# Three padded regions of a windowed attention share one product, and four images share each block of the later layers

## Chip, cores and metric

The kernel runs on one core of one Trainium2 chip. The metric is device time in microseconds (us); lower is better. PE is the matrix engine, PEld its weight loads, DVE the vector engine, ACT the scalar engine, POOL and SP the two others; a "q" behind a name is that engine's instruction queue.

## What is computed

Four images of 16x16 positions with 192 channels (1024 tokens, float32) pass six layers; 12 heads of 16 channels everywhere. Cut to what matters:

```
x = L0(x):  xn = LN(x); pad 16x16 to 28x28 with zeros; 4 windows of 14x14 per image
            qkv = xn @ Wqkv + b          # a padded position has q, k, v equal to the bias
            a = softmax(q k / 4 + rel_h + rel_w);  x += (a v) @ Wp + b  (real positions only)
            x += gelu(LN(x) @ W1 + b1) @ W2 + b2
x = x + L1(group_norm(x))                # global attention with relative positions, 256 keys
t = t + L2a(LN(t))                       # causal attention
t = t + L2f(LN(t))                       # rope attention (3 kv heads); then 16 experts, top 2
t = t + L3a(LN(t))                       # rope attention; h + silu(g W1) * (g W3) @ W2, 768 wide
t = t + L3f(LN(t))                       # shared expert + 8 experts, top 2; each 384 wide
```

An image's first window holds 14x14 real positions; the other three hold 14x2, 2x14 and 2x2 and are else padding.

## The kernel before, in words

Tokens lie in 8 tiles of 128, two tiles an image, four tiles a **pair** of images. The program is a row of 29 stages, each a block in which the five engines run their own instruction lists with semaphores, closed by a barrier of all engines (`stage`, L76 to L88). Dummy bfloat16 products (`fill`, L186 to L192) keep PE's granted clock up where PE has nothing to do. An fp32 product takes two PE instructions a chunk of 96 channels, so one dense product of 192 channels is four.

**Start.** `first_loads` (L243 to L274): SP loads the whole input and the constant blob, ACT two weights, DVE clears the PSUM banks and casts masks. `relative_setup` (L277 to L323): SP issues the other weights of the first layers (`start_loads`, the prefetches) and zeros 31 slot tiles in DRAM (L291); POOL sets ones and zeros (L297 to L304), DVE norms the first pair (`normalise`, L133 to L180), builds window tables (L920) and half of K's padding (L322), ACT the other half (L311).

**Layers 0 and 1.** `convolution_layers` (L924 to L1155) is one stage for both; the class `Relative` (L326 to L848) holds the steps and `late_and_main` interleaves them by hand. For a pair: PE turns the normed input (L400), ACT evacuates it (`act_input`, L630), POOL copies it into four padded windows per image (`pool_windows`, L742), PE makes queries and keys (`pe_queries`, `pe_keys`), DVE writes keys with their one-hot rows (`dve_keys`, L788), PE makes values of all windows from `xw`, 8 jobs of two half windows of 98 tokens (`pe_values`, L427 to L441), evacuated by ACT (`act_values`, L650). Then PE makes relative rows (`pe_relative_rows`, L455). SP moves row maxima into Q by DMA, four times a pair (`sp_max`, L724 to L731).

**Causal layers** (loop in `build`, L2243 to L2315). `causal_setup` (L1573 to L1616) is a stage of its own, with `fill` on PE. Then, once for each pair: `causal_project` (L1449 to L1570; xT evacuated at L1524, products through `dense`, L226), `attend` (L1217 to L1437: 24 units of an image, a tile and a pair of heads, with the mask added by a product at L1293; DVE norms behind it), and `route` (L1692 to L1760) in layer 2f or `feed_forward` (L1619 to L1689; products at L226 and L1683) in layer 3a. Both `route` stages of layer 3f stand behind layer 3a. The expert weights are loaded during the first projection; Q of layer 2f lies in the room of four experts that load later.

**Experts.** `sort_tokens` (L1775 to L1849) ranks the two picks of each token by expert into slots; in layer 2f POOL scatters 16 tiles of normed tokens to `slots_in` by indirect DMA (`scatter`, L1857 to L1862) under 260 fills. `experts` (L1906 to L2059) is a software pipeline (`pipeline`, L1884 to L1904: unrolled head and tail, a hardware loop between) of 31 slot tiles in either layer: SP loads a tile (L1933), PE turns it (L1959), makes gate and up (L1969), turns the hidden (L1978) and multiplies down (L1986), ACT evacuates y (L2019), SP stores it to `slots_out` (L1937); x and y have two buffers each. In layer 3f eight of the 31 tiles are the shared expert's, four ahead and four behind, POOL's scatter runs beside the first four, and at the end POOL gathers the picks (`gather`, L1865 to L1870), DVE sums them (`combine`, L1873 to L1881) and adds the shared part (L2049); the output is stored in a stage of its own (L2318 to L2324). For layer 2f the gather and the sum are in the `causal_setup` of layer 3a, under 240 fills.

The value jobs and the store are these lines:

```
        if self.windows:
            pe.wait_ge(self.xw_ready, ip + 1)
            for n in range(2):
                m, at = divmod((2 * j + n) * 98, WINDOWS * WN)
                ins = dense(nc, bank[0:98, n * C:(n + 1) * C], lambda k, r: w.xw[0:r, k, m, at:at + 98],
                            lambda k, r: w.wv[0:r, k, :], BIASED)
...
            def store(i, par, half):
                sp.wait_ge(y_out, i + 2)
                sp.dma_start(rows(env.slots_out, i), w.y[:, par, :]).then_inc(y_stored[par], 16)
```

Of the kernel before, what the change touches and what calls it, by code (L numbers as in the profile page):

```python
# [17 lines left out]
P = 128  # L18
# [19 lines left out]
assert SLOT_TILES == SORTED_TILES[8] + TILES  # L38

SHARED_FIRST = TILES // 2  # L40

WINDOW_BOX = [(0, 14, 0, 14), (0, 14, 14, 2), (14, 2, 0, 14), (14, 2, 14, 2)]
WINDOW_AT = [0, 196, 224, 252]

# [46 lines left out]
class Scratch:  # L91


    def __init__(self, sb):
        self.st = sb("norm_stats", [P, PT, 6])
        self.mv = sb("norm_mean_var", [P, PT, 2])
        self.v = sb("norm_v", [P, PT])
        self.a = sb("norm_a", [P, PT])
        self.w = sb("norm_w", [P, PT])
        self.y, self.y2 = sb("norm_rstd", [P, PT]), sb("norm_rstd_both", [P, PT])  # L100
# [32 lines left out]
def normalise_steps(nc, chain, s, dst, src, eps, centre, inner=None, tiles=(0, PT)):  # L133
# [24 lines left out]
    for t in range(*tiles):  # L158
        if centre:
            chain.free(nc.vector.tensor_scalar(dst[:, t, :], src[:, t, :], s.mv[:, t, 0:1], s.y[:, t:t + 1],  # L160
                                               ALU.subtract, ALU.mult))
        else:
            chain.free(nc.vector.tensor_scalar(dst[:, t, :], src[:, t, :], s.y[:, t:t + 1], None, ALU.mult))
        yield
# [10 lines left out]
def normalise(nc, chain, s, dst, src, eps, centre, inner=None, tiles=(0, PT)):  # L175
    for _ in normalise_steps(nc, chain, s, dst, src, eps, centre, inner, tiles):
        pass
    chain.wait()
# [16 lines left out]
def turn_second_image(nc, env, pe, src, turned, normed):  # L195

    banks, ident = env.banks, env.ident
    for c in range(2):
        for t in range(2):
            nc.tensor.transpose(banks[0:CH, c, t * P:(t + 1) * P], src[:, t, c * CH:(c + 1) * CH], ident[:, :])  # L200
    fill(nc, env, 20, 7)
    pe.wait_ge(normed, 1)
    for c in range(2):
        for t in range(2, PT):
            ins = nc.tensor.transpose(banks[0:CH, c, t * P:(t + 1) * P], src[:, t, c * CH:(c + 1) * CH], ident[:, :])
        ins.then_inc(turned, 1)


def turn_tiles(nc, banks, src, ident, turned, pe=None, tile_ready=None):


    for c in range(2):
        for t in range(PT):
            if c == 0 and tile_ready is not None:
                pe.wait_ge(tile_ready, t + 1)
            ins = nc.tensor.transpose(banks[0:CH, c, t * P:(t + 1) * P], src[:, t, c * CH:(c + 1) * CH], ident[:, :])
# [26 lines left out]
def first_loads(nc, env, d, w, blob):  # L243

    with stage(nc, env.names) as (block, sem):
        loaded, cast, cleared = sem("loaded"), sem("cast"), sem("cleared")

        @block.sync
        def _(sp):
            sp.dma_start(env.X[:], d["x"]).then_inc(loaded, 16)  # L250
            sp.dma_start(blob[:], d["small"]).then_inc(loaded, 16)
            for dst, src in w.loads[2:]:
                sp.dma_start(dst, src).then_inc(w.loaded, 16)
            sp.wait_ge(loaded, 32)

        @block.scalar
        def _(act):
            for dst, src in w.loads[0:2]:
                nc.scalar.dma_start(dst, src).then_inc(w.loaded, 16)

        @block.vector
        def _(dve):
# [4 lines left out]
            nc.vector.memset(env.ones16[:, :], 1.0).then_inc(cleared, 1)  # L267
            dve.wait_ge(loaded, 32)
# [4 lines left out]
            dve.wait_ge(cast, 3)  # L273
            dve.wait_ge(cleared, 4)  # L274


def relative_setup(nc, env, w, w1):  # L277

    with stage(nc, env.names) as (block, sem):
        loaded, steps, filled = w.loaded, sem("steps"), sem("filled")  # L280

        @block.sync
        def _(sp):
            start_loads(sp, w)
            for later in w.prefetch:

                for dst, src in later.loads:
                    sp.dma_start(dst, src).then_inc(later.loaded, 16)


            sp.dma_start(env.slots_in.rearrange("(t p) c -> p t c", p=P),  # L291
                         env.zeros[:, None, :].to_broadcast([P, SLOT_TILES, C])).then_inc(env.slots_zeroed, 16)

        @block.gpsimd
        def _(pool):
            chain = Chain(pool, filled)
            chain(nc.gpsimd.memset(w.V[:, :, :, HD:VW], 1.0))  # L297
            chain(nc.gpsimd.memset(w.xT[CH:CH + 1, 1, :], 1.0))
            chain(nc.gpsimd.memset(w.fxT[CH:CH + 1, 1, :], 1.0))
            chain(nc.gpsimd.memset(w.OT[CH:CH + 1, 1, :], 1.0))  # L300
            chain(nc.gpsimd.memset(w.xw[0:CH, :, :, :], 0.0))
            chain(nc.gpsimd.memset(w.xw[CH:CH + 1, 1, :, :], 1.0))
            chain(nc.gpsimd.memset(w1.V[:, :, :, HD:VW], 1.0))
            chain(nc.gpsimd.memset(w.rel_columns[:, :, :, HD:2 * HD], 0.0))  # L304

        @block.scalar
        def _(act):

            act.wait_ge(loaded, 16 * len(w.loads))
            for g in range(6):  # L310
                nc.scalar.activation(w.K[:, g, 1, :], w.hot[:, :], ACT.Identity, bias=w.kpad[:, g:g + 1])  # L311

        @block.vector
        def _(dve):
            chain = Chain(dve, steps)
# [2200 lines left out]
```

## Time and profile before

| | us |
|---|---|
| median of 3 runs (lowest to highest) | 1382.63 (1381.76 to 1388.01) |
| the profiled execution | 1377.92 |
| its span | 1376.1 |
| mean granted clock of PE (share of full speed) | 0.955 |
| busy: PE, DVE, ACT, POOL | 1214.7, 580.3, 392.4, 85.7 |

The span runs from the first to the last instruction of the profiled execution; the time of an execution lies 1.8 us above it. Times in a timeline count from the start of the span. A row of a timeline names the line, the tiles written and read, shapes and count, and in brackets how long the engine was idle before and what ended that.

### The profile page before, as it was taken

How to read it: one execution, taken by the hardware profiler on the slowest of the kernel's cores; microseconds unless marked ns; L12 is line 12 of the kernel's file. 1: busy time of each engine (PE TensorE's matmuls, PEld its weight loads, DVE VectorE, ACT ScalarE, POOL GpSimd, SP SyncE). 2: the span in 40 equal slices, each digit the busy share in tenths (PEclk: the TensorE clock that was granted, in tenths of full speed). 3: DMA queues.
4: the chain of work that ended last, by engine and by line, in shares of the span. 5: the costliest groups of instructions: out<-in, count | busy, mean ns of one | idle time of the engine just before them, and what ended most of it. 6: DMA issues, size and time to landing. Idle time of an engine off the chain costs nothing. (4 is left out here: it accounts for less than half of the span.)

```text
span 1376.1 us, 26986 instructions
## 1 busy us (share of the span) xinstructions
PE 1214.7 (88%) x10052; PEld 864.6 (63%) x10053; DVE 580.3 (42%) x1715; ACT 392.4 (29%) x939; POOL 85.7 (6%) x128
## 2 busy tenths in 40 slices
PE   1999999998987999998987999968989989889992
PEld 0677678675564767575665677746655756657771
DVE  5271344415361657575772122223753753312222
ACT  2223313322323535251430233301531531112230
POOL 2000000000000000000004000040000000130003
PEclk9999999989999999998997999989999999889996
DMA  9100000000000000670005011125500000121113
GB/s 231 64 3 3 0 2 4 1 2 2 1 2 1 1 1 2 131 214 1 1 2 141 24 49 49 43 56 135 156 1 0 1 1 1 33 67 46 52 43 100
DMA packets 32147, 57.27 MB, mean 42 GB/s; under 512 B 3557, under 2 KB 28870, under 8 KB 31018
## 3 DMA queue, kind: packets, MB, share of 16 engines
q1 hardware_dynamic: 28856, 48.47, 13.1%
q0 software_dynamic: 3072, 6.30, 1.5%
q8 instruction: 74, 1.21, 0.4%
q10 hardware_dynamic: 114, 1.04, 0.3%
q14 instruction: 31, 0.25, 0.1%
HBM read 41.83 MB, written 13.86 MB: 40 GB/s over the span
## 5 line engine op out<-in xcount | busy, mean ns | idle before, releaser
L192 PE MATMUL banks<-mask,ident 128*128 128x256 bf16 x1346 | 183.3, 295 | 35.9 <-issue 21.4
L192 PEld LDWEIGHTS banks<-mask,ident 128*128 128x128 bf16 x1346 | 139.0, 105 | 75.3 <-issue 49.8
L1969 PE MATMUL banks<-gu,sxT 96*128 x496 | 170.4, 486 | 1.1 <-ACT sxT L2005 0.6
L2031 DVE TENSOR_TENSOR h<-sg,banks 128x384 f32<-128x384 f32 x62 | 34.4, 554 | 250.0 <-ACT sg L2013 237.0
L226 PE MATMUL banks<-xT,weights 96*96 96x512 f32 (+3 forms) x288 | 132.6, 606 | 2.5 <-ACT xT L1524 1.7
L1356 ACT ACTIVATE work<-banks,nmax 128x128 f32<-128x128 f32 (+1 forms) x288 | 104.6, 418 | 97.0 <-DVE nmax L1395 96.7
L1969 PEld LDWEIGHTS banks<-gu,sxT 96*128 96x128 f32 x496 | 89.3, 190 | 51.0 <-issue 1.6
L1395 DVE TENSOR_REDUCE nmax<-banks 128x2 f32<-128x256 f32 (+1 forms) x144 | 80.0, 556 | 53.0 <-PE banks L1293 49.5
L226 PEld LDWEIGHTS banks<-xT,weights 96*96 96x96 f32 (+3 forms) x288 | 48.5, 175 | 65.7 <-issue 58.7
L1268 PE MATMUL banks<-K,Q 96*128 96x128 f32 (+1 forms) x384 | 78.5, 327 | 5.0 <-PEq L88 5.0
L569 PE MATMUL banks<-Q,K 64*98 64x196 f32 (+2 forms) x960 | 73.3, 291 | 9.6 <-ACT work L702 9.5
L702 ACT ACTIVATE work<-banks 98x1024 f32<-98x1024 f32 (+1 forms) x48 | 49.2, 1024 | 112.0 <-PE banks L569 112.0
L1404 DVE COPY work<-banks 128x256 f32<-128x256 f32 (+1 forms) x144 | 79.2, 550 | 1.0
L1986 PE MATMUL banks<-dn,ehT 128*128 x372 | 73.3, 334 | 6.4 <-issue 5.8
L569 PEld LDWEIGHTS banks<-Q,K 64*98 64x98 f32 (+1 forms) x960 | 62.2, 171 | 23.4 <-issue 22.4
L1304 PE MATMUL banks<-small,work 128*128 128x128 f32 x432 | 71.2, 274 | 0.5
L805 DVE TENSOR_REDUCE nmax<-banks 98x4 f32<-98x784 f32 (+1 forms) x48 | 52.6, 1099 | 42.8 <-PE banks L522 42.6
L2013 ACT ACTIVATE sg<-banks 128x384 f32<-128x384 f32 x62 | 30.4, 491 | 129.8 <-PE banks L1969 120.3
L1986 PEld LDWEIGHTS banks<-dn,ehT 128*128 128x128 f32 x372 | 60.6, 194 | 7.7 <-issue 7.7
L1268 PEld LDWEIGHTS banks<-K,Q 96*128 96x128 f32 x384 | 58.0, 190 | 8.7 <-issue 6.0
L1304 PEld LDWEIGHTS banks<-small,work 128*128 128x128 f32 x432 | 51.3, 141 | 8.0 <-ACT work L1356 2.2
L522 PE MATMUL banks<-K,Q 64*98 64x196 f32 (+1 forms) x384 | 47.9, 368 | 7.3 <-DVE nmax L805 7.0
(250 smaller groups left out, 1630.2 us busy)
## 6 DMA issues: line engine op xcount, KB each, us to landing
gu<-in_L2f_gu SPq DMA_DIRECT2D x1, 6912.0 KB
xin<-slots_in SPq DMA_DIRECT2D x62, 96.0 KB, 1.9
slots_out<-y SPq DMA_DIRECT2D x62, 96.0 KB
gu<-in_L3f_gu SPq DMA_DIRECT2D x1, 5184.0 KB
dn<-in_L2f_dn SPq DMA_DIRECT2D x1, 4608.0 KB
slots_in<-zeros SPq DMA_DIRECT2D x1, 2976.0 KB, 23.2
dn<-in_L3f_dn SPq DMA_DIRECT2D x1, 2592.0 KB
gu<-in_L2f_gu SPq DMA_DIRECT2D x1, 2304.0 KB
```

The costliest lines, as they stand in the source:

```text
L192: nc.tensor.matmul(env.banks[:, bank, first:first + 2 * P], env.ident16[:, :], env.mask16[:, :, :], start=True, stop=True)
L226: ins = nc.tensor.matmul(out, lhs(k, rows), rhs(k, rows), start=(k == 0), stop=(k == 1))
L569: ins = nc.tensor.matmul(self.env.banks[0:ck, 4 + hh, at:at + nq], k[r, k0:k0 + ck], q[r, q0:q0 + nq], start=True, stop=True)
L702: nc.scalar.activation(w.PT[0:ck, u % 3, :, :], self.env.banks[0:ck, 4:6, :], ACT.Exp).then_inc(self.exp_ready, 1)
L805: nc.vector.tensor_reduce(w.nmax[0:ck, b % 2, 0:2, :, g].rearrange("p t s -> p s t"), banks[0:ck, near[0]:near[0] + 2, 0:2 * keys].rearran ...
L1268: ins = nc.tensor.matmul(S(s)[r0:r0 + rn, hh, 0:lay.width(t)], lay.q(m, t, h, win), lay.k(m, t, h, win), start=(hh == 0 or kind != "causal ...
L1304: ins = nc.tensor.transpose(PTb(u)[0:ck, hh * lay.chunks(t) + c, 0:rows], w.Pr[0:rows, u % 3, hh, c * ck:(c + 1) * ck], ident[0:rows, 0:rows])
L1356: ins = nc.scalar.activation(w.Pr[0:rows, s % 3, hh, 0:lay.width(t)], S(s)[0:rows, hh, 0:lay.width(t)], ACT.Exp, bias=w.nmax[0:rows, s % 4 ...
L1395: nc.vector.tensor_reduce(w.nmax[0:rows, s % 4, :], S(s)[0:rows, :, 0:lay.width(t)], AX.X, ALU.max, negate=True).then_inc(max_ready, 1)
L1404: nc.vector.tensor_copy(w.PT[0:ck, u % 4, 0:n, 0:rows], PTb(u)[0:ck, 0:n, 0:rows]).then_inc(copied, 1)
L1969: ins = nc.tensor.matmul(banks[:, 2 + 2 * par + n, 0:EF], w.sxT[:, par, k, :], w.gu[:, bass.ds(e, 1), k, n * EF:(n + 1) * EF].rearrange("p ...
L1986: ins = nc.tensor.matmul(banks[:, 7, 0:C], w.ehT[:, par, f, :], w.dn[:, bass.ds(e, 1), f, :].rearrange("p o c -> p (o c)"), start=(f == 0) ...
```

## The change

**Start.** `relative_setup` goes; its memsets move into `first_loads`, its loads to the head of SP's list in the stage of layers 0 and 1 (`second_loads`), its norm, K padding and tables to the heads of DVE's and ACT's lists there. The input comes in two halves, the second behind the weights, and all first loads are in SP's queue.

**Layer 0.** Values are made in 3 jobs a pair, not 8: the real tokens of the three padded windows lie at rows 0, 32 and 64 of one 98-token product for each image; values of padded places come once from a product with zeros (the bias), copied to all six half windows of both images.

**Layers 2a to 3a.** One `causal_project`, `attend` (48 units), `route` and `feed_forward` for all four images; `causal_setup` goes. Q, K and more lie in the room of expert weights, so 11 of layer 2f's 16 experts load in `route`, and 8 of layer 3f's 9 in `feed_forward`. `attend` norms behind itself, three steps of DVE a unit in layer 2a, two else; the last image or tiles are normed in the next stage.

**Experts.** A slot row has a 193rd word, the row of its destination: the pick's own row in `picks_out`, or a spare row for an empty slot. SP writes all empty slots (31 and 23 tiles) during layer 0. POOL scatters first picks, renames the ids, and scatters second picks, in both layers within the sort. The expert loop stores y by one indirect DMA a tile from POOL, by ids that ACT's queue loads at the start of the stage; picks are then loaded by four plain DMAs. Layer 3f has 23 tiles in the loop; its shared expert is computed dense in the sort stage. The combination stage has 130 fills. The output is stored in four pieces behind each combination, and the last stage goes.

The diff, cut to its core:

```
 def first_loads(nc, env, d, w, w1, blob):
-            sp.dma_start(env.X[:], d["x"]).then_inc(loaded, 16)
+            sp.dma_start(env.X[:, 0:PT, :], d["x"][:, 0:PT, :]).then_inc(loaded, 16)
             sp.dma_start(blob[:], d["small"]).then_inc(loaded, 16)
+            sp.dma_start(*w.hot_load).then_inc(w.hot_loaded, 16)
+            for dst, src in w.loads:
                 sp.dma_start(dst, src).then_inc(w.loaded, 16)
+            sp.dma_start(env.X[:, PT:, :], d["x"][:, PT:, :]).then_inc(env.second_loaded, 16)
...
+def empty_slots(nc, env, sp):
+    for E, n in SORTED_TILES.items():
+        slots = env.slots[E].rearrange("(t p) c -> p t c", p=P)
+        sp.dma_start(slots[:, :, 0:C], env.zeros[:, None, :].to_broadcast([P, n, C])).then_inc(env.slots_zeroed, 16)
+        sp.dma_start(slots[:, :, C:C + 1], env.spare_ids[:, 0:n, None].bitcast(F32),
+                     allow_slow_non_contiguous=True).then_inc(env.slots_zeroed, 16)
...
-            for n in range(2):
-                m, at = divmod((2 * j + n) * 98, WINDOWS * WN)
+            for n, (m, at) in enumerate((((0, 0), (0, 98)), ((0, WN), (1, WN)), ((1, 0), (1, 98)))[j]):
...
+        elif self.windows:
+            act.wait_ge(self.pad_out, PAIR)
+            for n in range(1, WINDOWS):
+                r = span(WINDOW_ROW[n], WINDOW_BOX[n][1] * WINDOW_BOX[n][3])
+                for m in range(PAIR):
+                    ins = nc.scalar.activation(w.V[r, 8 * m + 2 * n, :, 0:HD],
+                                               bank[r, m * C:(m + 1) * C].rearrange("p (h d) -> p h d", d=HD), ACT.Copy)
...
+            act.wait_ge(w0.hot_loaded, 16)
+            for g in range(6):
+                nc.scalar.activation(w0.K[:, g, 1, :], w0.hot[:, :], ACT.Identity, bias=w0.kpad[:, g:g + 1]).then_inc(padded, 1)
+            L0.act_padding(act)
...
+            second_loads(nc, env, sp, w0)
             for L in (L0, L1):
                 for ip in range(2):
                     for b in range(4):
                         L.sp_max(sp, ip, b)
+                    if L is L0 and ip == 0:
+                        empty_slots(nc, env, sp)
...
-    units = [(m, t, hp) for m in range(PAIR) for t in range(lay.tiles) for hp in range(HP)]
+    units = [(m, t, hp) for m in range(IMAGES) for t in range(2) for hp in range(HP)]
...
+            if w.shared:
+                pe.wait_ge(w.experts_loaded, 16 * (len(w.expert_loads) + len(w.last_loads)))
+                for ip in range(IMAGES // PAIR):
+                    for f in range(NF):
...
+                        for n in range(2):
+                            at = n * EF + f * P
+                            ins = dense(nc, banks[:, 2 + n * NF + f, :], lambda k, r: w.gu[0:r, one, k, at:at + P],
+                                        lambda k, r: w.pair_xT[0:r, ip, k, :])
...
             fill(nc, env, 60 if w.shared else 260, 7)
+        @block.gpsimd
+        def _(pool):
+            pool.wait_ge(env.slots_zeroed, 64)
+            pool.wait_ge(slots_ready, 1)
+            for t in range(TILES):
+                scatter_own(nc, env, w, t, 0, first_picks[t // PT])
+            for half in range(2):
+                pool.wait_ge(first_picks[half], 16 * PT)
+                own_ids(nc, env, w, renamed, span(half * PT, PT), 1)
+                pool.wait_ge(renamed, half + 1)
+                for t in range(half * PT, half * PT + PT):
+                    scatter_own(nc, env, w, t, 1, second_picks)
...
+            ids = w.slots_dram[:, C:C + 1].rearrange("(t p) c -> p t c", p=P)
+            nc.scalar.dma_start(w.ids[:, 0:n_tiles, None], ids, allow_slow_non_contiguous=True).then_inc(ids_loaded, 16)
...
+            pool.wait_ge(ids_loaded, 16)
+            for i in range(n_tiles):
+                pool.wait_ge(y_out, i + 2)
+                nc.gpsimd.indirect_dma_start(
+                    env.picks_out[:, :], bass.IndirectOffsetOnAxis(ap=w.ids[:, i:i + 1].bitcast(U32), axis=0),
+                    w.y[:, i % 2, :], None).then_inc(y_stored[i % 2], 16)
```

## Rows read from the trace of the kernel before

**Rows 1.** Stretches: length, busy PE PEld DVE ACT POOL (instructions), granted clock, DMA share, GB/s.

```profile
0.00:29.20 29.20, 0.00 (x0) 0.01 (x1) 19.96 (x49) 6.44 (x8) 7.25 (x12) 1.00 0.89 220
441.00:561.70 120.70, 113.00 (x916) 82.61 (x917) 73.70 (x204) 54.79 (x146) 1.23 (x4) 0.99 0.01 1
561.70:728.20 166.50, 151.26 (x1116) 107.17 (x1116) 108.64 (x352) 58.08 (x154) 4.46 (x7) 0.95 0.28 72
714.10:728.20 14.10, 11.05 (x64) 8.62 (x64) 7.43 (x40) 1.67 (x4) 0.83 (x1) 0.76 0.01 2
728.20:772.50 44.30, 35.19 (x292) 27.72 (x292) 5.55 (x22) 0.00 (x0) 15.60 (x16) 0.85 0.42 110
772.50:908.50 136.00, 130.31 (x603) 93.01 (x603) 31.78 (x62) 44.32 (x126) 0.00 (x0) 1.00 0.15 45
908.50:951.10 42.60, 31.21 (x240) 24.83 (x241) 13.15 (x54) 0.00 (x0) 17.17 (x23) 0.80 0.30 79
951.10:973.70 22.60, 20.95 (x86) 11.48 (x87) 11.24 (x20) 7.15 (x13) 0.82 (x1) 1.00 1.10 235
951.10:1192.00 240.90, 222.74 (x1422) 151.96 (x1422) 127.79 (x420) 74.77 (x177) 3.31 (x4) 0.96 0.14 34
1192.00:1376.10 184.10, 149.68 (x745) 107.71 (x745) 43.63 (x100) 38.83 (x126) 30.91 (x32) 0.91 0.21 63
```

**Rows 2.** Timeline of the start and layer 0: start, length, engine, line, instruction.

```profile
10.86 0.23 DVE L269 CAST ident<-small 128x128 bf16<-128x128 f32 x1 [5.17 <-DMA small<-in_small]
...
13.63 5.14 ACT L311 ACTIVATE K<-hot,small 128x784 f32<-128x784 f32 x6
...
14.57 2.73 DVE L110 TENSOR_SCALAR norm_a<-norm_v 128x4 int32<-128x4 int32 x1
...
32.50 16.68 PE L226 MATMUL banks<-xT,weights 96*96 96x512 f32 x32 [0.86 <-ACT xT L630]
...
49.02 10.62 PE L226 MATMUL banks<-weights,xw 96*98 96x192 f32 x64
```

**Rows 3.** A DMA issue of the page: size, us to landing.

```profile
slots_in<-zeros SPq DMA_DIRECT2D x1, 2976.0 KB, 23.2
```

**Rows 4.** Waits of SP, 100 to 210 us: sum, times, longest.

```profile
SPq L729 <- DVE R L830: 106.8, 3, 94.6
```

**Rows 5.** Timeline of PE, projection of layer 3a, one pair.

```profile
953.87 7.11 PE L226 MATMUL banks<-xT,weights 96*96 96x512 f32 x16 [0.34 <-ACT xT L1524]
960.81 2.76 PE L226 MATMUL banks<-weights,xT 96*128 96x192 f32 x16
```

**Rows 6.** Timeline of PE, layer 2f's attention: mask product of units 12, 13, 24.

```profile
599.93 0.28 PE L1293 MATMUL banks<-mask,ident 128*128 128x256 bf16 x1
...
601.26 0.28 PE L1293 MATMUL banks<-mask,ident 128*128 128x256 bf16 x1
...
619.99 0.28 PE L1293 MATMUL banks<-mask,ident 128*128 128x256 bf16 x1
```

**Rows 7.** Timeline of PE, feed-forward of layer 3a, one pair.

```profile
1019.52 0.61 PE L200 MATMUL banks<-small,xn 128*96 128x128 f32 x4 [0.77 <-PEq L88]
...
1025.23 20.84 PE L226 MATMUL banks<-xT,w 96*128 96x512 f32 x48 [0.71 <-ACT xT L1651]
1045.91 8.02 PE L1683 MATMUL banks<-w,work 128*128 128x192 f32 x48
```

**Rows 8.** Timeline of POOL, last scatter of layer 2f's sort.

```profile
753.21 0.96 POOL L1860 DMA_INDIRECT slots_in<-M,slot_index  x1 [0.30 <-issue]
```

**Rows 9.** Timeline of PE, two up-products in layer 2f's expert loop.

```profile
815.18 2.75 PE L1969 MATMUL banks<-gu,sxT 96*128 x8
...
819.28 2.75 PE L1969 MATMUL banks<-gu,sxT 96*128 x8
```

**Rows 10.** Timeline of PE, last fills of the combination stage.

```profile
932.39 18.00 PE L192 MATMUL banks<-mask,ident 128*128 128x256 bf16 x149 [1.73 <-issue]
```

**Rows 11.** Timeline, end of layer 3f's experts.

```profile
1361.67 0.33 ACT L2019 ACTIVATE y<-banks 128x192 f32<-128x192 f32 x1 [9.53 <-remote]
```

More of the change, by code:

```diff
@@ L163, in normalise_steps @@
             chain.free(nc.vector.tensor_scalar(dst[:, t, :], src[:, t, :], s.y[:, t:t + 1], None, ALU.mult))
+        if half_normed is not None and t == PT - 1:
+            chain.wait()
+            nc.vector.sem_inc(half_normed, 1)
         yield
@@ L204, in turn_second_image @@
         for t in range(2, PT):
[L205 to L216, printed above, removed]
+            ins = nc.tensor.transpose(banks[0:CH, first_bank + c, t * P:(t + 1) * P],
+                                      src[:, PT + t, c * CH:(c + 1) * CH], ident[:, :])
         ins.then_inc(turned, 1)
@@ L272, in _ @@
             nc.vector.tensor_scalar(env.above16[:, :], env.mask[:, :], 0.0, None, ALU.is_lt).then_inc(cast, 1)
[L273 to L315, printed above, removed]
-            normalise(nc, chain, env.ahead_s, env.ahead, env.X[:, 0:PT, :], 1e-5, True)
-            dve.wait_ge(loaded, 16 * len(w.loads))
-            for _ in window_tables_steps(nc, chain, w):
-                pass
-            for g in range(6):
-                chain.free(nc.vector.tensor_scalar(w.K[:, g, 0, :], w.hot[:, :], w.kpad[:, g:g + 1], None, ALU.add))
-            chain.wait()
@@ L1101, in input_ahead @@
             def input_ahead(pair):
+                if pair == 1:
+                    dve.wait_ge(env.second_loaded, 16)
                 yield from normalise_steps(nc, chain, env.ahead_s, env.ahead, env.X[:, span(pair * PT, PT), :], 1e-5, True)
                 chain.wait()
+            normalise(nc, chain, env.ahead_s, env.ahead, env.X[:, 0:PT, :], 1e-5, True)
             dve.sem_inc(L0.input_ready, 1)
+            dve.wait_ge(w0.hot_loaded, 16)
+            for g in range(6):
+                chain.free(nc.vector.tensor_scalar(w0.K[:, g, 0, :], w0.hot[:, :], w0.kpad[:, g:g + 1], None, ALU.add))
+            dve.wait_ge(w0.loaded, 16 * len(w0.loads))
+            for _ in window_tables_steps(nc, chain, w0):
+                pass
+            chain.wait()
             dve.sem_inc(L0.tables_ready, 1)
+            dve.wait_ge(padded, 6)
             for g in range(6):
@@ L1240, in ends_image @@
         def ends_image(u):
[L1241 removed]
+            return u // (HP * 2) if 0 <= u < U and (u + 1) % (HP * 2) == 0 else None
         def S(u):
@@ L1383, in _ @@
             chain = Chain(dve, steps)
-            other = env.X[:, span((1 - ip) * PT, PT), :]
-            ahead = normalise_steps(nc, chain, env.ahead_s, env.ahead, other, 1e-5, True, inner)
-            behind = None
-            both = kind == "causal" and behind_eps is not None
+            behind = iter(())
             for s in range(U + 10):
@@ L1566, in _ @@
-            if rope:
-                pe.wait_ge(bank_read, 4)
-                fill(nc, env, 18, 4)
-            else:
-                fill(nc, env, 10, 7)
-def causal_setup(nc, env, w, before=None):
+            if rope:
+                fill(nc, env, 12, 7)
+            turn(0)
+            pe.wait_ge(w.loaded, 16 * len(w.loads))
+            if biased:
+                pe.wait_ge(filled, len(w.xTs) + 1)
+            for p in range(PAIRS):
+                for i, (n, c, sw) in enumerate(products):
+                    g = NP * p + i
+                    if i == 2 * per:
+                        values(p)
+                    if i == 3 * per and p + 1 < PAIRS:
+                        turn(p + 1)
+                    if g >= 6:
+                        if rope:
+                            pe.wait_ge(bank_read, g - 5)
+                        elif g == 6:
+                            pe.wait_ge(Q_out, 6)
+                        else:
+                            pe.wait_ge(bank_read, 1)
+                    if i < 2:
+                        pe.wait_ge(xT_ready, 2 * p + 2)
+                    at = ((n * per + sw) * 2 + c) * CH
+                    dense(nc, bank(g), lambda k, r: w.wqk[0:r, k, at:at + CH], lambda k, r: w.xTs[p][0:r, k, :],
+                          w.in_rows).then_inc(product_done, 1)
@@ L2403, in _padded_keys, with _window_places @@
     return out.reshape(a.shape[:-1] + (6 * P,))
+def _window_places(n):
+    places = [(r, k) for r in range(WS) for k in range(WS)]
+    real = [(r, k) for r, k in places if r < WINDOW_BOX[n][1] and k < WINDOW_BOX[n][3]]
+    padding = [place for place in places if place not in real]
+    return padding[:WINDOW_ROW[n]] + real + padding[WINDOW_ROW[n]:]
 def _one_hot_rows(np, positions):
```

879 lines of the change are left out of this document (447 added, 432 removed).

## The prediction

> **What bounds the kernel now.** I read three views in order. First the busy times by stretch: PE has matmuls in most of each [rows 1], so a stretch ends when PE runs out of work or of permission. What differs is whether the work is needed: the head (29.2 us) has none, and the combination of picks after layer 2f's experts (42.6 us) holds dummy matmuls alone, at a granted clock of 0.80. Second the timelines, for the instruction that PE waits for and the length of its useful passes. Third the waits and DMA issues, for what new transfers may cost. The stretches that are merged are three causal layers done pair by pair, 120.7, 166.5 and 240.9 us: each of their stages begins with norms and turns that give PE little to do, and ends with a drain.
>
> The profiled execution took 1377.92 us, 1.8 more than its span; the median of the three runs is 4.7 above it. The sum is made against the profiled execution. About 0.5% (7 us) is what a measurement can tell from no change.
>
> **A. Start and layer 0.** DVE waits for the small blob until 10.86, which lands with the whole input and the first weights; a second stage then norms the first pair and pads K, and the queries start at 32.50 [rows 2]. One norm instruction of 128x4 numbers took 2.73 us there, beside memsets on POOL. The change halves the input ahead of the blob, moves these memsets to the load stage, and hands the norm to PE before DVE's other work. I estimate half of 10.86, 5.6, for the blob, and 3 more for casts and barrier: 8.6. Then ACT sets the pace: it fills six K pads (5.14, and 1.3 for a table [rows 2]) and copies V's padding, 2 × 1.15 at the pads' price per column, before it evacuates the turned input: 17.5. The norm is done by then if it takes under 8 us. Queries start at about 19.1: **−13.4**; between −8 (the loads gain little) and −15.
>
> A pair's values were 64 passes in 10.62 us [rows 2]. 24 stay, 4.0 us, but the middle product is evacuated by six small ACT copies, which I put at 1.2 us more: −6 a pair, **−12.5** with rounding and the single extra product against it. Nothing hid these passes, PE being what computes there; ends −8 (if DVE's keys become the end of the phase) and −13.
>
> SP also writes empty slots in layer 0: 6912 rows and 6912 single words, where 3968 rows landed in 23.2 us [rows 3]. At that price per packet all take 81 us. The second pair's maxima queue behind them, but SP stands waiting 94.6 us for those anyway [rows 4]: cost 0, or up to +30 if a word costs twice a row. Start loads of 4.4 MB move to the beginning of layer 0, ahead of SP's first maxima; they are due only in layer 1, and take 20 us at the head's 220 GB/s [rows 1]: 0.
>
> **B. Causal layers.** A projection has two passes of 7.1 and one of 2.8 in a stage of 22.6 [rows 1, 5]; the two pairs in one stage pay head and tail once, 2×17.0 + 6.3 = 40.3 against 45. Attention, 45.8 a pair: the second image takes 619.99−601.26 and one interval of 1.33 more, 20.06 [rows 6]; four images in one stage are 45.8+2×20.06 = 85.9 against 91.6. Feed-forward: 28.9 us of passes a pair after a head of 5.7, and 2 behind [rows 7]: 65.4 against two stages of over 36. Route: 14.1 with DVE busy 7.4 [rows 1]; one for all tiles has the same instructions twice as wide: 18.9 in layer 3f, and 15 in 2f, where six of eight tiles are normed behind attention. So layer 2f comes to 40.3+85.9+15 = 141.2, **−25.3**, and layer 3a with 3f's route to 40.3+85.9+65.4+18.9 = 210.5, **−30.4**. Layer 2a has shorter passes but loses a setup stage whose fills warmed the clock: 26.6 of projection, 84 to 87 of attention, 2 to 3 for the clock: **−5**. The ends: DVE, busy 108.6 of 2f's 166.5, norms behind attention and could pace it, up to +3 a layer; a clock that starts low costs as much again: −42 in all; or −66.
>
> Fewer expert weights load early, since Q and K lie in their room: 6.3 MB leave in 2f's route, 29 us at 220 GB/s, under 15+44 of route and sort. Cost 0, up to +5. Of layer 3f, 4.6 MB leave under the feed-forward: 0.
>
> **C. Experts.** Layer 2f's sort, 44.3 us, is ended by PE's 260 fills; POOL's sixteenth scatter starts at 753.21, 18 us earlier, at 0.96+0.30 apiece [rows 1, 8]. Two passes with a wait between add some 5: 0; if they queue behind the 6.3 MB, still under the fills. The expert loop: up-products 4.10 us apart [rows 9], PE without a gap. The y store moves from SP to POOL in indirect form: 1.26 us of POOL a tile, a round trip that I bound by 1.3 and, with landing, 4 us, against the 8.2 of two buffers. Pace unchanged; the tail is longer by **+2** (0 to +4).
>
> Combination, 42.6: sixteen indirect gathers go; PE's last 149 fills came after a wait named "issue" [rows 10]. Now four plain loads of 393 KB (1.8 each at 220 GB/s, after 2 to land) and 130 fills, 15.7 at the price of the 149. DVE, 13.15 us busy [rows 1], starts when the first load is in, some 5: 18 to 20. **−22.6**; ends −18 and −25.
>
> Layer 3f, sort to output, 184.1 [rows 1]. After: sort 1.6 of ranking, the shared expert's 48 dense passes of 512 columns in 20.6 and its down-products in 8 (both as the feed-forward's [rows 7]), 60 fills 8, and 3 for waits on instructions: 42. Experts: 136.0 less 31×4.10 leaves 8.9 around the loop; 23×4.10+8.9 = 103. Then four loads, combination and output, 12. Together 157, **−27**. It stood high before since 8 shared tiles went through the loop, and gathers, loads and sums behind it, with ACT held 9.53 us ahead of its last y [rows 11]. Ends: −10 (the sort at 47, the tail at 25) and −37.
>
> Sum: −13.4−12.5−5−25.3−30.4+2−22.6−27 = −134. 1377.9−134 = 1244; the runs shown stand up to 5 above the profiled execution, so I say **1247**.
>
> **The rivals.**
> 1. *Four-byte columns are slow.* Each expert stage loads its ids first, 3968 and 2944 words, and POOL stores no y before. As many rows took 23.2 us [rows 3]; the third y needs its buffer about 22 us into the stage. At that price the wait is 0 to 3 us. At twice it, 46 and 34, PE stands still 25 and 13 us: 1247+38 = 1285. For: no such transfer is in the trace. Against: words carry less than rows. 12%. The Trainium skill (DMA: Bandwidth & Descriptors, Rules for kernel authors) speaks against such columns: a non-contiguous last dimension is lowered to one descriptor per element, to be rearranged. By that rule each id is a packet of its own, and this rival's 1285 stands for what it would do here; no transfer in the trace of before shows it.
> 2. *Instruction supply.* PE stands idle with "issue" as reason just when gathers have run, and ACT waits 9.53 us for the last tile beside others [rows 10, 11]. All 54 tiles now store indirectly, and the shared expert runs beside scatters. At 0.5 us for each of 54 stores and 32 scatters, 43 us less 15 under fills: 1275. Against: a loop's instructions need not come twice. 12%.
> 3. *Slower than before.* The y store sets the loop's pace: with two buffers a round trip of over 8.2 us makes half of itself the pitch. To eat 134 us plus 7 over 54 tiles the pitch must reach 6.7, a round trip of 13.4; ten times the 1.26 between scatters [rows 8] that shows how fast POOL issues. 2%; about 1392.
> 4. *Merging gives little*: DVE paces attention and each stage starts on a low clock; B gives 25 instead of 61: 1283. 8%.
> 5. *The change doesn't do what it says*, padded values computed still in both pairs: 1259. 2%.
>
> **Chances.** The forecast 64%, the rivals 12, 12, 2, 8 and 2. The forecast alone reaches from 1222 to 1268 with its bounds, not all at one end together; to hold rivals 1, 2 and 4 the range goes to 1214 to 1288. All but rival 3 are faster by over 0.5%: 0.97; 0.01 within it; slower 0.02.
>
> **What the profile will show.** Right: queries at 19 us; 24 value passes a pair; stages of 40, 86 and 65 us in layer 3a; a pitch of 4.10 in both expert loops; a combination of 20; a sort of 42 in layer 3f. Wrong: PE idle early in an expert stage while POOL waits for ids (1); PE waits named "issue" inside the loops or 3f's sort (2); ACT held ahead of each y (3); DVE over nine tenths busy in attention, or PE's granted clock below 0.9 there (4). It would be wrong as a whole if the maxima of layer 0's second pair came late behind the empty slots.

## The result and the profile after

Over ten runs of each kernel the changed kernel takes 1250.02 us in the median (1245.35 to 1264.45), the kernel before 1375.43 (1363.77 to 1388.01). Over the runs that count as fast the ratio is 0.911, with a 95% interval of 0.906 to 0.916. The profiled execution of the changed kernel took 1258.56 us with a span of 1256.8, against 1377.92 and 1376.1 before; it lies 8.5 us above its kernel's median, the one before 2.5. So the two traces below differ by 119.4 us, and the medians by 125.4; the forecast was 1247.

The busy times by stretch, columns as in [rows 1]: first stage; layers 0 and 1; layer 2a; layer 2f; its sort; its experts; the combination; layer 3a with 3f's route; 3f's sort, experts and output.

```profile
0.00:9.20 9.20, 0.00 (x0) 0.01 (x1) 6.29 (x12) 0.00 (x0) 3.72 (x9) 1.00 0.80 221
9.20:426.10 416.90, 376.86 (x4642) 261.61 (x4642) 167.26 (x494) 120.40 (x212) 7.48 (x32) 0.96 0.15 27
426.10:546.80 120.70, 110.71 (x863) 79.30 (x863) 80.94 (x248) 54.71 (x145) 1.83 (x4) 0.95 0.00 1
546.80:686.90 140.10, 130.59 (x991) 92.82 (x991) 99.58 (x300) 57.32 (x151) 3.21 (x3) 0.98 0.29 79
686.90:724.00 37.10, 32.53 (x292) 27.59 (x292) 5.55 (x22) 0.00 (x0) 15.95 (x18) 0.95 0.62 156
724.00:868.50 144.50, 134.27 (x603) 94.75 (x603) 31.78 (x62) 44.27 (x126) 29.59 (x31) 0.95 0.16 43
868.50:887.70 19.20, 16.05 (x130) 13.45 (x130) 12.92 (x54) 0.00 (x0) 0.00 (x0) 0.90 0.27 83
887.70:1099.40 211.70, 200.15 (x1277) 136.86 (x1277) 118.61 (x363) 71.48 (x171) 2.97 (x5) 0.98 0.18 47
1099.40:1256.80 157.40, 135.62 (x639) 93.57 (x639) 39.83 (x92) 32.97 (x101) 37.87 (x41) 0.95 0.19 54
```

Against [rows 1] this gives the balance, step by step as the prediction summed it:

| step | predicted | between the two traces |
|---|---|---|
| start, layers 0 and 1 (441.0 before, 426.1 after) | −25.9 | −14.9 |
| layer 2a (120.7, 120.7) | −5 | 0.0 |
| layer 2f without experts (166.5, 140.1) | −25.3 | −26.4 |
| its sort (44.3, 37.1) | 0 | −7.2 |
| its experts (136.0, 144.5) | +2 | +8.5 |
| combination (42.6, 19.2) | −22.6 | −23.4 |
| layer 3a, 3f's route (240.9, 211.7) | −30.4 | −29.2 |
| 3f's sort, experts, output (184.1, 157.4) | −27 | −26.7 |

Four steps came out within 1.2 us, and four did not. The timeline of the start (start in us, length, engine, line, instruction) shows how far the first one held:

```profile
7.44 0.23 DVE L277 CAST ident<-small 128x128 bf16<-128x128 f32 x1
...
10.50 5.14 ACT L1027 ACTIVATE K<-hot,small 128x784 f32<-128x784 f32 x6
...
11.03 0.17 DVE L108 TENSOR_SCALAR norm_a<-norm_v 128x4 int32<-128x4 int32 x1
...
15.55 2.13 ACT L657 ACTIVATE V<-banks 98x1152 f32<-98x1152 f32 x2
...
17.66 1.43 ACT L612 ACTIVATE xT<-banks,small 96x512 f32<-96x512 f32 x2
...
19.15 17.39 PE L226 MATMUL banks<-xT,weights 96*96 96x512 f32 x32 [2.63 <-ACT xT L612]
...
36.38 4.08 PE L226 MATMUL banks<-weights,xw 96*98 96x192 f32 x24
...
41.59 0.54 PE L437 MATMUL banks<-tables,R 96*32 96x96 f32 x16 [1.13 <-ACT V L632]
```

The norm instruction that took 2.73 us beside POOL's memsets [rows 2] takes 0.17. ACT's pads and padding copies do end last, and the queries start at 19.15. The values are 24 passes in 4.08 us, and 5.21 us after their start the rows begin, with PE waiting 1.13 us for ACT. So 13.4 and 6.1 us were gained by 42 us, as summed, less 0.7 by which the queries and keys took longer (17.23 us from the first query to the first value, for 16.52). The rest of that step was lost behind it. PE in layer 0, after (first fence) and before (second), at the same place of the order of work:

```profile
105.64 1.87 PE L551 MATMUL banks<-Q,K 64*98 64x196 f32 x32 [0.64 <-ACT work L705]
107.44 1.18 PE L570 MATMUL banks<-work,V 98*17 98x196 f32 x57
112.12 0.24 PE L570 MATMUL banks<-work,V 98*17 98x4 f32 x7 [3.51 <-issue]
112.29 2.93 PE L226 MATMUL banks<-weights,OT 96*128 96x192 f32 x8
115.01 3.46 PE L226 MATMUL banks<-xT,weights 96*96 96x512 f32 x4
```

```profile
124.43 1.24 PE L588 MATMUL banks<-work,V 98*17 98x196 f32 x64
125.60 1.57 PE L226 MATMUL banks<-weights,OT 96*128 96x192 f32 x8
127.01 1.88 PE L226 MATMUL banks<-xT,weights 96*96 96x512 f32 x4
```

Within one group of 64 products PE stands 3.51 us with no releaser but "issue", which it did not before, and then the same eight products take 2.93 us, not 1.57: the half of its clock. Four windows of the changed kernel tell where the half clock (1.2 of 2.4 GHz) was granted: at the first relative rows, behind that idle, at the relative rows near 282 us, and at the start of layer 2a.

```profile
41.60:50.00 8.40, 8.40 (x132) 6.95 (x136) 1.12 (x2) 1.33 (x3) 0.00 (x0) 0.59 0.01 2
...
109.00:128.00 19.00, 15.88 (x130) 9.19 (x131) 4.17 (x21) 2.98 (x5) 0.00 (x0) 0.82 0.95 121
...
282.00:292.20 10.20, 10.20 (x155) 8.21 (x158) 1.67 (x3) 1.24 (x3) 0.00 (x0) 0.50 0.01 2
...
426.10:436.00 9.90, 9.04 (x18) 4.19 (x19) 4.85 (x25) 4.57 (x8) 1.83 (x4) 0.52 0.00 2
```

### The profile page after: what moved, and what is told of

Read it like the earlier page. It is cut to its first block and busy times, and to the rows that moved or that the text cites. A ratio compares the mean times of both kernels' runs of the same rounds, so it can differ in the third digit from the quotient of the medians.

```text
span 1256.8 us, 24963 instructions
## 1 busy us (share of the span) xinstructions
PE 1136.8 (90%) x9437; PEld 800.0 (64%) x9438; DVE 562.8 (45%) x1647; ACT 381.1 (30%) x906; POOL 102.6 (8%) x143
## 3 DMA queue, kind: packets, MB, share of 16 engines
q10 hardware_dynamic: 6944, 0.03, 0.3%
## 5 line engine op out<-in xcount | busy, mean ns | idle before, releaser
L1997 PE MATMUL banks<-gu,sxT 96*128 x432 | 151.4, 494 | 0.9 <-issue 0.4
L226 PE MATMUL banks<-xT,weights 96*96 96x512 f32 (+3 forms) x256 | 126.6, 641 | 7.1 <-ACT xT L1482 4.4
L193 PE MATMUL banks<-mask,ident 128*128 128x256 bf16 x863 | 109.3, 285 | 18.7 <-PEq L86 8.0
L2061 DVE TENSOR_TENSOR h<-sg,banks 128x384 f32<-128x384 f32 x54 | 29.9, 554 | 214.1 <-ACT sg L2041 214.1
L193 PEld LDWEIGHTS banks<-mask,ident 128*128 128x128 bf16 x863 | 86.4, 102 | 38.1 <-issue 23.1
L1997 PEld LDWEIGHTS banks<-gu,sxT 96*128 96x128 f32 x432 | 79.1, 193 | 45.8 <-issue 3.7
L810 DVE TENSOR_REDUCE nmax<-banks 98x4 f32<-98x784 f32 (+1 forms) x48 | 52.6, 1099 | 42.8 <-PE banks L504 42.6
L2085 POOL DMA_INDIRECT picks_out<-y,ids x54 | 51.6, 956 | 209.0 <-ACT y L2047 209.0
L2014 PE MATMUL banks<-dn,ehT 128*128 x324 | 62.0, 327 | 1.9 <-ACT y L2047 1.2
L2014 PEld LDWEIGHTS banks<-dn,ehT 128*128 128x128 f32 x324 | 51.3, 190 | 3.0 <-issue 3.0
L504 PEld LDWEIGHTS banks<-K,Q 64*98 64x98 f32 (+1 forms) x384 | 32.5, 174 | 16.2 <-issue 13.2
```

The lines of the kernel that those rows point to most:

```text
L193: nc.tensor.matmul(env.banks[:, bank, first:first + 2 * P], env.ident16[:, :], env.mask16[:, :, :], start=True, stop=True)
L226: ins = nc.tensor.matmul(out, lhs(k, rows), rhs(k, rows), start=(k == 0), stop=(k == 1))
L504: ins = nc.tensor.matmul(banks[0:ck, near[hh], t * keys:(t + 1) * keys], q[r, t * ck:(t + 1) * ck], k[r, 0:keys], start=True, stop=True)
L810: nc.vector.tensor_reduce(w.nmax[0:ck, b % 2, 0:2, :, g].rearrange("p t s -> p s t"), banks[0:ck, near[0]:near[0] + 2, 0:2 * keys].rearran ...
L1997: ins = nc.tensor.matmul(banks[:, 2 + 2 * par + n, 0:EF], w.sxT[:, par, k, :], w.gu[:, bass.ds(e, 1), k, n * EF:(n + 1) * EF].rearrange("p ...
L2014: ins = nc.tensor.matmul(banks[:, 7, 0:C], w.ehT[:, par, f, :], w.dn[:, bass.ds(e, 1), f, :].rearrange("p o c -> p (o c)"), start=(f == 0) ...
```

## The experiments

The theory was: the stage sums of the prediction hold, and what is missing was lost where PE waited for its instructions (while long writes run) and to half clock where PE had waited. Rivals are named with each run. Where an edit sits in one stage, that stage's length in the trace decides, since medians of the same kernel differ by some us.

**The same kernel again.**

> The changed kernel once more. Theory: its shares of the gain come out stage by stage as in the first profile (start and layers 0 and 1 416.9 us behind a first stage of 9.2, layer 2a 120.7, layer 2f 140, its sort 37, its experts 144.5, combination 19.2, layer 3a with 3f's route 211.7, sort 39.7, experts and output 117.3), each within 2 us. Rival: some of these are chance of one execution, above all the PE idle of 3.5 us named issue at 108 us of layer 0 and the low clocks behind it and at the start of layer 2f's experts; then they are gone or elsewhere here, and the span is some 8 to 13 us shorter.

Median 1254.95 (ratio 0.912, 0.904 to 0.920). All stages repeat within 0.2 us, but for layers 0 and 1: 414.8. The idle named issue is there, 2.96 us, with half clock behind it; the half clock at 43 us is not. So the idle is of the kernel, and where the half clock falls inside layers 0 and 1 differs from one execution to the other.

**Words of the empty slots later.** In `empty_slots` (layer 0) the write of the words goes; layer 2a's projection does it on SP's queue:

```
-        sp.dma_start(slots[:, :, C:C + 1],
...
+            if not rope:
+                empty_words(nc, env, sp)
```

> The 6912 single words of the empty slots are written in layer 2a's projection; the rows of zeros stay in layer 0. Theory: the words fill all DMA queues for 5 us and delay the next chunk of PE's instructions (3.5 us idle, then a low clock, 6.9 us in all), so the stage of layers 0 and 1 falls from 416.9 to about 410, and layer 2a may pay instead, up to 7 us. Rival one: the rows of zeros do it (or the maxima behind both); then the stage stays at 415 to 417. Rival two: chance of one execution; then it differs as much in the unchanged kernel beside it.

Layers 0 and 1 took 408.1 us and layer 2a did not grow, as the theory had it. But the kernel with the ids late, further down, has the words in their old place and took 410.2, so the length does not decide; and PE's idle is still there, with the rows of zeros alone:

```profile
102.68 1.18 PE L575 MATMUL banks<-work,V 98*17 98x196 f32 x57
105.26 0.24 PE L575 MATMUL banks<-work,V 98*17 98x4 f32 x7 [1.40 <-issue]
```

So the words are not the cause that I had taken them for.

**Words twice** (written a second time, to spare rows).

> The 6912 single words of layer 0 are written twice, the second time to spare rows nobody reads, in the same place. Theory (words hold up PE's instructions): the stage of layers 0 and 1, 410 to 417 us as changed and 408.1 without the words, grows by 4 to 9 us over the changed kernel's, with another idle of PE named issue of 3 us or more between 105 and 135 us. Rival (chance): 410 to 418 as before, PE's longest idle named issue under 4 us and only one.

413.6 us, with an idle of 2.14 us at that place: no more than the changed kernel shows (416.9 and 3.51, run again 414.8 and 2.96). The rival held; the number of words does not decide.

**All empty slots later,** from layer 0's first pair to layer 2a's projection, on SP's queue too:

```
-                    if L is L0 and ip == 0:
-                        empty_slots(nc, env, sp)
...
+            if not rope:
+                empty_slots(nc, env, sp)
```

> All empty slots, rows and words, are written in layer 2a's projection instead of layer 0. Theory (any long write there delays PE's instructions; the rows alone left 1.4 us, with the words 1.6 to 3.5, and before the change none): PE's idle named issue near 104 us goes, under 0.5 us is left, and layers 0 and 1 take 405 to 412 us; layer 2a's projection and attention, whose instructions come in the same way, gain such an idle and grow by 1 to 5 us. Rival (the idle comes of the instruction stream's own length, wherever the writes are): 1.4 us or more stays near 104 us.

The idle is gone, and the clock of this place is whole: PE's timeline, where the 64 products now run through, and the window around it:

```profile
107.07 1.24 PE L570 MATMUL banks<-work,V 98*17 98x196 f32 x64
```

```profile
100.00:128.00 28.00, 27.05 (x365) 18.09 (x363) 9.67 (x45) 7.86 (x17) 0.00 (x0) 1.00 0.01 2
```

In the kernel run again the same window had 24.64 us of PE at 0.70. Layers 0 and 1 took 409.9 (half clock came at other waits), and layer 2a, with the writes now in it, 31.6 and 89.0: no idle there, where I had expected 1 to 5 us. That the idle in layer 0 comes of the long write is shown by its going and coming. That the write holds up PE's instructions is borne out by the transfers of the queue that a page of the profile names q8 instruction. In the changed kernel none of them starts between 101 and 108 us; one does between 108 and 109, when the group of 64 products has already run since 107.44. With the writes moved, it starts between 102 and 104, 3 us or more ahead of that group. Here are the two (transfers, MB, share of the window), the changed kernel first:

```profile
q8 instruction: 1, 0.02, 10.1%
```

```profile
q8 instruction: 1, 0.02, 3.0%
```

In layer 2a's projection no transfer of q8 starts while the writes run, so there was none to hold up. That this is why layer 2a bears the same write is likely, but no run tried it.

**Half clock at the start of layer 2a.** 37 dummy products in PE's waits at the end of layer 1, the last 16 of them behind its last product:

```
+                if N is None:
+                    fill(nc, env, 7, 0)
                 L.pe_weigh(pe, ip, 5)
...
+            fill(nc, env, 16, 0)
```

> 37 dummy products stand in the waits of PE in the last 11 us of layer 1 and behind its last product. Theory (layer 2a's projection takes 31.6 us, not 26.6, since PE came to it with a granted clock at half): the projection falls to 26.5 to 28, while layers 0 and 1 grow by 0 to 1. Rival (the clock falls whatever stands in those gaps, or the projection is slow for the second pair's norm and ACT's copies): 30 or more stays.

PE in layer 2a, timeline of the changed kernel (first) and of this one (second), and this one's window of the projection (third):

```profile
426.19 1.91 PE L201 MATMUL banks<-small,ahead 128*96 128x128 f32 x8 [2.17 <-PEq L86]
428.87 6.99 PE L226 MATMUL banks<-xT,weights 96*96 96x512 f32 x8 [0.77 <-ACT xT L1482]
```

```profile
416.23 1.05 PE L201 MATMUL banks<-small,ahead 128*96 128x128 f32 x8 [1.27 <-PEq L86]
418.10 3.65 PE L226 MATMUL banks<-xT,weights 96*96 96x512 f32 x8 [0.82 <-ACT xT L1491]
```

```profile
416.20:441.90 25.70, 22.46 (x90) 12.95 (x90) 12.84 (x36) 13.28 (x24) 1.82 (x4) 1.00 0.01 1
```

The same passes at full clock, 25.7 us for 31.6, and the end of layer 1 does not grow. The theory held: a term of the sum, 2 to 3 us for the clock, was twice that. In the kernel before, the half clock fell into the setup stage (first window), and the projection behind it (second) had the whole clock:

```profile
441.00:444.80 3.80, 3.14 (x14) 1.90 (x14) 0.00 (x0) 0.00 (x0) 1.22 (x3) 0.59 0.00 0
444.80:455.00 10.20, 9.88 (x39) 5.94 (x40) 4.04 (x6) 5.23 (x9) 0.00 (x0) 1.00 0.01 2
```

**Dummy products ahead of the relative rows** (7 in the first pair's wait, 4 in the others').

> 7 dummy products stand in PE's wait of 1.13 us ahead of the first pair's relative rows, and 4 ahead of the rows of the three other pairs (0.54 us of wait). Theory (the half clock of 10 us at 43 us, seen in 3 of 9 profiles, and that at 280 us, in 3, begin at those waits): none of half clock begins between 40 and 60 us nor at 275 to 285, and the stage is under 412 us if none comes elsewhere. Rival (half clock comes at any of the stage's waits, by the order of its beats): it begins at another wait, and the stage stays in 407 to 418.

No half clock began there, but some 30 us of it came at another wait, and the stage took 419.4 us:

```profile
40.00:60.00 20.00, 19.54 (x438) 14.37 (x437) 9.96 (x27) 4.79 (x18) 0.00 (x0) 1.00 0.01 3
205.00:245.00 40.00, 38.53 (x457) 30.70 (x455) 8.17 (x38) 12.07 (x20) 0.00 (x0) 0.62 0.01 2
```

The rival held in so far as half clock comes at other waits when these are filled. That filling them moved it is not shown: the plain store, the two steps and the uneven steps, further down, leave these waits as they were, and had half clock of 27 to 31 us from 204 to 216 us on. Length times what is missing of the granted clock gives an estimate of the loss: 419.4 × 0.05 here, 416.9 × 0.04 after, 408.1 × 0.03 with the words late, 407.0 × 0.02 with the 37 dummy products. What is left is 396 to 400 us in each (to 2 us, as the clock has two digits).

**Attention in two stages of two images.** Edit: `attend` takes a first image and a count, and is called twice a layer.

> Attention of four images is done in two stages of two images each, in all three layers, everything else as changed. Theory (ramp and drain are paid once in place of twice): each layer's attention grows by 5 to 6 us, from 85.3 to about 91 in layers 2f and 3a and from 89.1 to about 93 in layer 2a, 16 us in all. Rival (DVE paces four images, merging gives little): under 2 us a layer.

Two stages of layer 2a, and two of layer 2f:

```profile
458.10:504.80 46.70, 43.01 (x401) 33.40 (x401) 32.94 (x90) 20.81 (x61) 0.00 (x0) 1.00 0.00 1
504.80:552.50 47.70, 43.48 (x401) 33.28 (x401) 36.52 (x122) 20.95 (x61) 0.00 (x0) 1.00 0.01 2
592.50:637.50 45.00, 43.04 (x401) 33.40 (x401) 31.06 (x78) 20.80 (x61) 0.00 (x0) 1.00 0.00 1
637.50:682.60 45.10, 43.08 (x401) 33.34 (x401) 33.19 (x98) 20.95 (x61) 0.00 (x0) 1.00 0.00 1
```

90.1 for 85.2 in layer 2f, 94.4 for 89.1 in 2a: merging is worth 4.9 to 5.3 us a layer. The median is 1275.45 against 1254.95 of the changed kernel run again; the three attentions are some 15 of these 20.5 us. The rival of merged stages that give little falls.

**DVE's steps behind layer 2a's attention:** two a unit, and (with another edit below) two or four.

> In layer 2a's attention DVE norms behind with two steps a unit, not three. Theory (three steps make DVE late for each unit's maximum, and PE waits): attention of layer 2a falls from 89.1 to some 86, near the 85.3 of layers 2f and 3a. Rival (the steps left over pile up ahead of each image's sum, which then comes later): it stays at 89 or grows to 92.

89.2 us: the rival held. The short units do come sooner; what takes that back is likely the rest of the norm, which the program finishes ahead of each image's sum.

> Two edits in stages of their own. In layer 2a's attention DVE norms with two steps behind a unit over one key tile and four behind a unit over two; theory (the norm there is twice as long, and three steps hold up the short units, two leave a pile at the image's end): 85.5 to 87.5 us, from 89.1. Rival (DVE has no room at all for the second norm): 88.5 or more. In layer 3f's sort 8 dummy products stand for 60; theory (they end the stage, POOL and DVE are done 14 and 7 us ahead of its end): 39.7 falls to 33 to 34, and the expert stage behind it keeps its 117 within 3 us. Rival (the expert stage pays in clock): it grows by 3 us or more.

92.4 us, at a granted clock of 0.98, so up to 1.8 us of it may be half clock:

```profile
459.20:551.60 92.40, 84.04 (x773) 65.58 (x773) 68.67 (x212) 41.19 (x121) 0.00 (x0) 0.98 0.01 2
```

Even without them it is no gain. Compare DVE in the two merged attentions of the changed kernel, layer 2a (two norms for an image) and 2f (one):

```profile
457.70:546.80 89.10, 82.36 (x773) 64.20 (x773) 68.11 (x212) 41.12 (x121) 0.00 (x0) 1.00 0.01 2
587.10:672.40 85.30, 81.93 (x773) 64.26 (x774) 62.98 (x176) 41.11 (x121) 0.00 (x0) 1.00 0.01 1
```

5.1 us more of DVE, and 3.8 us more of stage: three ways of spreading it gave 89.1, 89.2 and 92.4. That the second norm costs this is likely from the two rows, but no run left it out. In layer 3f's sort, the second edit of this kernel, 8 dummy products for 60 gave 34.0 us for 39.7, and the experts behind it 119.0 for 117.3 (both counted to 0.4 us ahead of the span's end): 4 us gained, as expected.

**Ids behind the third tile.** They are loaded at the stage's start by ACT's queue; here by SP's, behind the third tile:

```
-            nc.scalar.dma_start(w.ids[:, 0:n_tiles, None], ids,
...
+                if isinstance(i, int) and i == 2:
+                    sp.dma_start(w.ids[:, 0:n_tiles, None], ids,
```

> The ids of an expert stage are loaded by SP behind the third tile, not by ACT's queue at the start. Theory: the ids ran ahead of the first two x tiles (the first turn came 3.9 us behind the stage's start, before the change 2.3, and the clock fell to half for the first up-product, 5.48 us, before 2.84), so layer 2f's experts fall from 144.5 by about 4 us and layer 3f's by about 0 to 2; POOL's first store waits for y alone. Rival: the start is slow for the clock alone, which fell for want of work in the sort's end; then 144 stays.

140.9 and 116.0 us, for 144.5 and 117.3. But the kernel with the words late has the ids in their old place and 141.3: 3.1 us of the first stage are half clock, which falls on the first up-products in some executions and ends ahead of them in others. From the first up-product and the stage's edges:

| layer 2f's experts | stage | first up-product | first to fourth | fourth to last | PE's end to stage's end |
|---|---|---|---|---|---|
| before | 135.9 | 3.74 | 10.14 | 110.70 | 2.94 |
| changed | 144.5 | 5.65 | 13.24 | 110.69 | 6.50 |
| words late | 141.3 | 5.56 | 10.14 | 110.69 | 6.50 |
| ids late | 140.9 | 5.06 | 10.14 | 110.69 | 6.54 |
| plain store | 140.8 | 5.68 | 12.99 | 110.69 | 3.05 |

So the ids cost about 0.6 us here, not the 4 of the theory, and 1.4 in layer 3f (first up-product at 3.47 for 4.82). Without them the first up-product still comes 1.3 us later than before the change; why is open.

**A plain store of y** from SP in the order of slots (which leaves out bringing each token's y to its place).

> The expert loop stores y by a plain DMA from SP in order of slots, so the picks that are summed are not the tokens' own (that part is left out); loads, ids and products stay. Theory (the indirect store costs only at the tail): tiles stay 4.11 us apart, and each expert stage falls by 2 to 4 us, all of it behind PE's last product. Rival (indirect stores hold up PE's instructions or the start): the stages fall by 5 us or more, or PE's idle named issue within them goes.

The loop is the same to 0.01 us (the table), and PE's end stands 3.05 us ahead of the stage's end, not 6.50; in layer 3f, 15.04 for 16.05. The indirect store costs 3.5 and 1 us, behind PE's last product, and nothing in the loop: the theory held, but layer 3f's stage fell by 1 us where 2 to 4 were expected.

**Three edits together:** empty slots in layer 2a, the 37 products, and 8 for 60.

> Three edits that helped alone are put together: the empty slots written in layer 2a's projection, the dummy products at the end of layer 1, and 8 for 60 of them in layer 3f's sort. Theory (they act in stages of their own): layers 0 and 1 405 to 412 us without idle named issue, layer 2a's projection 26 to 27, layer 3f's sort 34; about 12 us less than the changed kernel's median of 1250, so 1236 to 1242, and 0.89 to 0.905 of the time before. Rival (half clock comes at other waits instead and takes it back): 1246 or more.

Median 1236.59 (1227.02 to 1244.88), ratio to the kernel before 0.900 (0.895 to 0.905), against 0.911 (0.906 to 0.916) for the change alone. The windows of layers 0 and 1, layer 2a's projection and 3f's sort:

```profile
9.20:413.20 404.00, 371.05 (x4679) 258.77 (x4679) 167.24 (x494) 120.51 (x212) 7.48 (x32) 0.98 0.06 14
413.20:442.40 29.20, 25.84 (x90) 13.96 (x91) 12.83 (x36) 13.28 (x25) 1.83 (x4) 0.88 1.15 175
1082.80:1116.70 33.90, 32.43 (x136) 19.17 (x136) 10.27 (x30) 5.07 (x8) 15.84 (x18) 0.95 0.14 47
```

Layers 0 and 1 came out at 404.0, without the idle. The projection took 29.2, not 26 to 27, with some half clock again.

## Why the prediction was right or wrong

**Start and layers 0 and 1, −25.9, measured −14.9.** The first two terms held: queries at 19.15, as forecast, and 6.1 us a pair for the values. The step that failed is the cost 0 for writing the empty slots. I looked for it in the maxima behind the writes, which were never late; it came by PE's instructions, an idle of 1.4 to 3.5 us with half clock behind it. In the changed kernel's trace this took 6.6 us: from that group of 64 products to the end of the four products of 512 columns behind it 10.96 us, for 4.39 before. Another 3.4 us had no term at all: the half clock at the first relative rows, which took 9.17 us for 5.82. With the 0.7 of the queries these are 10.7 of the 11.0 that are missing.

**Layer 2a, −5, measured 0.** Two terms were mis-sized: the clock (2 to 3 us; warmed, the projection is 5.9 us shorter) and attention, 89.1 for 84 to 87, likely for the second norm on DVE. The setup stage that went had been PE's warming.

**Layers 2f and 3a.** −26.4 and −29.2 for −25.3 and −30.4. Attention of four images took 85.2 and 85.3 us for 85.9 of the sum; splitting it again showed why. The projection of layer 2f took the 40.3 of the sum, although 6.3 for head and tail is 0.7 more than [rows 1, 5] give (22.6 less 17.0). Inside layer 3a the projection was 44.8, not 40.3, and feed-forward and route 64.0 and 17.6 for 65.4 and 18.9: errors that cancel, so that the sum is better than its parts.

**Layer 2f's sort, 0, measured −7.2.** The step that failed is that the 260 fills end the stage, at a fixed length. Before, PE stood idle between them with "issue" as reason, 7.8 us in all, at a granted clock of 0.85 [rows 1], and they took 41.7 us; after, 2.2 us and 0.95, and 32.8. What made these waits fewer was not tried. And with the fills shorter it is POOL that ends the stage: its last scatter starts at 719.43 in the changed kernel and at 704.93 in the one with three edits, 5.3 and 5.7 us ahead of PE's first product of the next stage, while PE stands idle for 2.35 us ahead of that product in one and for 8.06 in the other:

```profile
724.70 2.18 PE L193 MATMUL banks<-mask,ident 128*128 128x256 bf16 x14 [2.35 <-PEq L86]
```

```profile
710.58 3.15 PE L193 MATMUL banks<-mask,ident 128*128 128x256 bf16 x14 [8.06 <-PEq L86]
```

That last scatter starts 32.5 us into the stage, for 25.0 before: two passes cost 7.5 us, not the 5 of the forecast.

**Experts of layer 2f, +2, measured +8.5.** The table above gives its parts: 1.9 of a later first product, of which the ids are 0.6, then 3.1 of half clock and 3.6 of a longer tail. Only the last was in the sum, and too small. The loop did not change.

**Combination and layer 3f, −22.6 and −27, measured −23.4 and −26.7.** DVE ends the combination as summed. Within 3f the sort was 39.7 for 42 and the rest 117.3 for 115.

**The rivals.** Slow words (rival 1) fell: POOL's first store waited for y, and the ids had landed 5.1 us after their issue. First POOL's timeline, then the ids' row among the DMA issues (KB, median us to landing):

```profile
744.03 0.95 POOL L2085 DMA_INDIRECT picks_out<-y,ids  x1 [23.64 <-ACT y L2047]
```

```profile
ids<-slots ACTq DMA_DIRECT2D x1, 15.5 KB, 5.1
```

ACT's queue on the page (packets, MB, share):

```profile
q10 hardware_dynamic: 6944, 0.03, 0.3%
```

The Trainium skill (DMA: Bandwidth & Descriptors, Rules for kernel authors) has a non-contiguous last dimension lowered to one descriptor per element. The trace agrees: that queue carried 6944 packets, for 3968 and 2944 words. What followed from it here was 0.6 and 1.4 us. My bound, 23.2 us for as many packets [rows 3], was priced by a transfer of rows among other loads. Rival 2 (instruction supply) holds in layer 0 alone, with long plain writes, not in the loops nor in 3f's sort, where I had put it. Rival 3 falls with the loop's unchanged 4.11, rival 4 with the split attention; rival 5 with 24 passes.

The forecast of 1247 lies 3 us under the median, and that closeness is luck. Between the two traces the sum of −134 was 15 us too hopeful: terms missed by 11, 5 and 6.5 us, and a sort that gained 7 unforeseen made up for part of it. The rest is made up by the 3 us added to the sum, and by a profiled execution of the changed kernel that lies 8.5 us above its median.

## What to carry to other kernels

A stage that is merged saves its head and drain, some 5 us a time here, and this can be summed from intervals of the old trace. What such a sum leaves out is what the old stages did by the way: a setup under fills warmed the clock for the next. And a long transfer that nothing waits for is not free: look whether PE shows an idle named "issue" while it runs.

## What was not expected of the hardware

Plain writes of 54 tiles from SP's queue in layer 0 came with a PE idle named "issue", 1.4 to 3.5 us in all eleven profiles of kernels that have them there, none in both without them; the same writes in layer 2a left none. Most of PE's half clock in layers 0 and 1 began behind that idle or behind waits of 0.5 to 1.1 us, and not always the same ones: at 43 us in the first profile of the changed kernel, and not there in the second. Length times missing clock makes it some 13 of the 15 us between 404 (at 0.98) and 419 (at 0.95) of that stage.
